# Expert outputs gathered into the residual by adding DMAs in the next stage

### Which function is being tuned?

```python
x = x + _L0_xattn_ref(_layernorm(x), ctx_1024, ...)
x = x + _L0_attn_ref(_layernorm(x), ...)
x = x + _L0_ffn_ref(_layernorm(x), ...)      # mixture of experts, K = 2 of E = 8
x = x + _L1_xattn_ref(_layernorm(x), ctx_1024, ctx_1024, mask, ...)
x = x + _L1_attn_ref(_layernorm(x), ...)
x = x + _L1_ffn_ref(_layernorm(x), ...)

def _L0_ffn_ref(x, ...):
    top_vals, idx = jax.lax.top_k(scores, K)
    xs = xt[:, None, :] * weights[:, :, None]
    for e in range(E):
        mask = (idx == e)
        h = silu(xs @ w1[e].T + b1[e])
        y = y + sum((h @ w2[e].T + b2[e]) * (xs @ w3[e].T + b3[e]) * mask, axis=1)
    return y + z                              # z: the shared expert

def _L1_xattn_ref(query, key_, value, mask, ...):
    scores = (query @ Wq.T + bq) @ (key_ @ Wk.T + bk).T / sqrt(E)
    attn = softmax(where(mask == 0, -inf, scores))
    return attn @ (value @ Wv.T + bv) @ Wo.T + bo
```

### What was edited?

The gathers move from the end of phase B to the beginning of phase C. They write to `X` itself, with `compute_op=ALU.add`, so VectorE's 16 additions are gone. For each pair of tiles GpSimd issues the two gathers of `k = 0`, waits until they have landed, and issues the two of `k = 1`. Pair 0 comes ahead of the inverse deviations of pair 0, pairs 1 to 3 behind them. VectorE waits for pair 0 ahead of its statistics, and for pairs 1 to 3 ahead of the first `stat4`. `row_of` now lives as long as the program.

```diff
 def phase_b(...):
             @block.gpsimd
                 for r in range(2):
                     pool.wait_ge(y_out[r], 16 * len(range(r, GROUPS, 2)))
                 pool.wait_ge(rows_ready, 1)
-                for t in range(TILES):
-                    for k in range(K):
-                        pool.indirect_dma_start(gathered[K * t + k], None, ys_dram,
-                                                bass.IndirectOffsetOnAxis(row_of[:, K * t + k:K * t + k + 1], 0)).then_inc(g_in[t // 2], 16)
...
                 second(GROUPS - 1)
-                for t in range(TILES):
-                    if t % 2 == 0:
-                        dve.wait_ge(g_in[t // 2], 16 * K * 2)
-                    for k in range(K):
-                        step(dve.tensor_tensor(X[:, t, :], X[:, t, :], gathered[K * t + k], ALU.add))
...
 def phase_c(...):
+                def add_expert_rows(i):
+
+                    for k in range(K):
+                        if k > 0:
+                            pool.wait_ge(added[i], 16 * 2 * k)
+                        for t in (2 * i, 2 * i + 1):
+                            n = K * t + k
+                            pool.indirect_dma_start(X[:, t, :], None, ys_dram, bass.IndirectOffsetOnAxis(row_of[:, n:n + 1], 0),
+                                                    compute_op=ALU.add).then_inc(added[i], 16)
+
                 step.restart()
+                add_expert_rows(0)
                 for r in (0, 1):
                     inverse_deviation(0, r)
+                for i in range(1, PAIRS):
+                    add_expert_rows(i)
                 iteration(0, True, False)
...
                             if nxt and name == "stat4":
+                                if isinstance(i, int) and i == 0 and r == 0:
+                                    for n in range(1, PAIRS):
+                                        dve.wait_ge(added[n], 16 * 2 * K)
                                 statistics(i + 1, r)
...
+                dve.wait_ge(added[0], 16 * 2 * K)
                 for r in (0, 1):
                     statistics(0, r)
```

More of the change, by code:

```diff
@@ L939, with phase_b @@
 ROUND_BACK, SCALE_BACK = 2, 4
-def phase_b(nc, A, X, XN3T, chosen, slot_of, xs_dram, ys_dram, xs_out, q_dram):
+def phase_b(nc, A, X, XN3T, chosen, slot_of, row_of, xs_dram, ys_dram, xs_out, q_dram):
     with ExitStack() as ctx:
@@ L970, in phase_b @@
         shift = sb("shift", [P, K * TILES])
-        row_of = sb("row_of", [P, K * TILES], I32)
         b1_of = sb("b1_of", [P, C, GROUPS])
@@ L984, in phase_b @@
         turn_ps = x2_ps[0]
-        gathered = [raw[m][:, c, :] for m in range(3) for c in range(C)] + [xs[r][:, m, :] for r in range(2) for m in range(HALF)]
         w_in = three("w_in")
@@ L1000, in phase_b @@
         rows_ready = sem("rows")
-        g_in = [sem(f"g_in{t}") for t in range(TILES // 2)]
         v_steps = sem("vsteps")
@@ L1452, with phase_c @@
 HIDDEN = -1e38
-def phase_c(nc, A, X, XN3T, prefetch):
+def phase_c(nc, A, X, XN3T, row_of, ys_dram, added, prefetch):
     with ExitStack() as ctx:
@@ L2346, in program @@
         slot_of = ctx.enter_context(nc.sbuf_tensor("slot_of", [P, TILES, K], F32))
+        row_of = ctx.enter_context(nc.sbuf_tensor("row_of", [P, K * TILES], I32))
+        added = [ctx.enter_context(nc.semaphore(f"added{i}")) for i in range(PAIRS)]
         xs_out = ctx.enter_context(nc.semaphore("xs_out"))
@@ L2355, in program @@
         phase_a(nc, A, X, XN3T, chosen, slot_of, xs_dram, xs_out)
-        phase_b(nc, A, X, XN3T, chosen, slot_of, xs_dram, ys_dram, xs_out, q_dram)
-        phase_c(nc, A, X, XN3T, prefetch)
+        phase_b(nc, A, X, XN3T, chosen, slot_of, row_of, xs_dram, ys_dram, xs_out, q_dram)
+        phase_c(nc, A, X, XN3T, row_of, ys_dram, added, prefetch)
         phase_d(nc, A, X, XN3T, q_dram, out, raw_in)
```

### What does the profiler show before the change?

How to read it: one execution, slowest core, us unless ns; L and a number is a source line. 1 busy time by engine, 2 the same in 40 slices (tenths; PEclk the granted TensorE clock), 3 DMA queues, 4 the chain that set the end, 5 groups by cost and what they waited for, 6 DMA issues and landing times. The chain is left out here.

```text
span 1865.6 us, 25430 instructions
## 1 busy us (share of the span) xinstructions
PE 1643.7 (88%) x8562; PEld 1300.2 (70%) x8562; DVE 1166.6 (63%) x2602; ACT 594.3 (32%) x1276; POOL 569.9 (31%) x417
## 2 busy tenths in 40 slices
PE   6999999999999999839888999994698885588987
PEld 2777777777777777627677888883455553587876
DVE  2445565656565656748887999994233455377772
ACT  2434343444334343312223556561000001412121
POOL 2644343534344444021111222124000001623242
PEclk9989999999999999959999999997698897699998
DMA  5220102020201010023323787883814450400000
GB/s 213 79 80 22 70 24 80 23 79 22 71 31 69 32 67 12 11 89 130 122 93 133 282 305 278 310 278 107 317 67 179 150 198 18 135 7 6 11 6 17
DMA packets 74655, 196.86 MB, mean 106 GB/s; under 512 B 7088, under 2 KB 26544, under 8 KB 67152
## 3 DMA queue, kind: packets, MB, share of 16 engines
q1 hardware_dynamic: 62512, 170.15, 25.5%
q10 hardware_dynamic: 9504, 17.31, 2.8%
q0 software_dynamic: 2560, 8.39, 1.4%
HBM read 173.02 MB, written 39.58 MB: 114 GB/s over the span
## 5 line engine op out<-in xcount | busy, mean ns | idle before, releaser
L560 POOL TENSOR_TENSOR pa_kinv<-pa_kn,pa_mhalf 128x16 f32<-128x16 f32 x64 | 186.3, 2910 | 270.9 <-DVE pa_kn L631 270.5
L698 DVE CUSTOM_DVE_ANT_0 pa_logit<-pa,pa_bias 128x257 f32<-128x257 f32 x128 | 54.0, 423 | 147.4 <-issue 146.4
L1282 POOL TENSOR_TENSOR pb_hid_lo<-pb_gated,pb_hid_hi 128x256 fp32r<-128x256 f32 x60 | 69.0, 1164 | 216.1 <-ACT pb_hid_hi L1246 215.5
L60 PE MATMUL pb<-pb_xn_hi,pb_w_lo 128*128 128x256 f32 (+1 forms) x368 | 121.7, 331 | 9.7 <-DVE pb_w_lo L1312 9.7
L1312 DVE TENSOR_TENSOR pb_w_lo<-pb_raw,pb_w_hi 128x2048 fp32r<-128x2048 f32 x51 | 124.0, 2434 | 8.4 <-ACT pb_w_hi L1192 8.4
L60 PE MATMUL pd<-pd_wgu_hi,pd_xT_lo 128*128 128x352 f32 x256 | 91.6, 358 | 36.2 <-DVE pd_xT_lo L2205 13.6
L500 ACT ACTIVATE pa_prob<-pa_logit,pa_nmax 128x257 f32<-128x257 f32 x128 | 65.4, 511 | 182.2 <-DVE pa_nmax L698 182.0
L61 PE MATMUL pb<-pb_xn_lo,pb_w_hi 128*128 128x256 f32 (+1 forms) x368 | 120.3, 327 | 0.0
L62 PE MATMUL pb<-pb_xn_hi,pb_w_hi 128*128 128x256 f32 (+1 forms) x368 | 119.9, 326 | 0.0
L1192 ACT ACTIVATE pb_w_hi<-pb_raw 128x2048 fp32r<-128x2048 f32 x51 | 97.5, 1916 | 58.0 <-PE pb L62 42.9
L60 PE MATMUL pa<-pa_wk_hi,pa_ctx_lo 128*128 128x512 f32 x256 | 109.5, 428 | 0.0
(11 more groups left out here) (373 smaller groups left out, 4361.7 us busy)
## 6 DMA issues: line engine op xcount, KB each, us to landing
pb_raw<-experts SPq DMA_DIRECT2D x51, 1024.0 KB, 6.0
pc_ctxT<-ctxT SPq DMA_DIRECT2D x8, 2056.0 KB, 11.7
pa_ctx_raw<-ctxT SPq DMA_DIRECT2D x32, 512.0 KB, 4.0
pc_keys<-ctx SPq DMA_DIRECT2D x32, 512.0 KB, 12.7
pb_q_raw<-ffn_w ACTq DMA_DIRECT2D x33, 256.0 KB, 2.8
quantised<-pb_q_turn ACTq DMA_DIRECT2D x33, 256.0 KB, 2.5
XN3T<-expert_rows SPq DMA_DIRECT2D x15, 512.0 KB, 6.4
XN3T<-b SPq DMA_DIRECT2D x15, 512.0 KB, 5.2
```

Of the source, the lines that this page charges most:

```text
L60: pe.matmul(out, ll, rh, start=start, stop=False)
L560: pool.tensor_tensor(dst, src, mhalf[0:src.shape[0], :], ALU.pow).then_inc(done, 1)
L698: dve.tensor_tensor_reduce(logit[r][:], s_ps[r][:, 0:LK], bias[:], -1.0, 3e38, ALU.add, ALU.min, nmax[r][:]).then_inc(l_ready, 1)
L1282: pool.tensor_tensor(hT[1][:, o, :], h[:, o, :], cast(hT[0][:, o, :]), ALU.subtract).then_inc(hid_lo, 1)
```

### How fast was the old version?

| | before |
|---|---|
| median of 3 runs | 1870.66 us (1864.69 to 1872.14) |
| the profiled execution | 1867.37 us, span 1865.6 us |
| TensorE busy | 1643.7 us (88%) |
| VectorE busy | 1166.6 us (63%) |
| GpSimd busy | 569.9 us (31%) |
| indirect gathers | queue q0, 2560 packets, 8.39 MB in the whole span |

### Faster or slower?

The edit saved 1.3% of the run time.

| | before | after |
|---|---|---|
| median | 1867.68 us (4 runs, 1858.98 to 1872.14) | 1841.93 us (4 runs, 1835.52 to 1845.76) |
| ratio | | 0.9865, 95% interval 0.9834 to 0.9895 |
| the profiled execution | 1867.37 us, span 1865.6 us | 1835.52 us, span 1833.7 us |

The ratio stands for 25 us, by its interval for 20 to 31 us. The page's first part after the change: VectorE has 16 instructions fewer and is busy for 12 us less; the instruction counts of the other engines are unchanged.

A forecast was written before the change was run, and what follows sets the result against it. The prediction took the border of the two stages to be bound by latency, TensorE idle for 42.07 us. Weights asked for 27 us earlier, less some 2 us of gather delay, leave 25 us: 1845 us, range 1836 to 1856.

The forecast's parts named there:

- The main mechanism: Stage border: gathers and adds leave the chain ahead of the next stage's weight requests, so the border follows the last store.
- the forecast's 25 us: Whole kernel: the gain left from weights asked for 27 us earlier, after some 2 us of delay by gathers.
- second term: Stage border: the first two gathers compete with the weight loads and delay TensorE's start by some 2 us.
- The weights are asked for 27 us earlier: Stage border: it comes right after the last store, at about 1285.5, so weight requests go out 27 us earlier.
- The first two gathers delay TensorE's start by some 2 us: Stage border: 512 KB of gathers beside 2 MB of weights landing within 9.6 us, delay taken in proportion.
- A wave is two adding gathers; it takes 6 us, eight waves follow one another, and a wave may take 9 us without cost: Next stage's start: eight waves end at about 1334, 25 us before they are needed, hidden under TensorE's weight products.
- The vector adds are no gain of their own: Stage border: the saved 11 us of VectorE adds count within the 25 us, not besides them.
- The context loads: Next stage: the gathers push these loads back; nothing was counted for it.
- The way to a slower kernel: Next stage: waves of 15 us under full queues end at 1406, 47 us late, giving 1890 us; chance of slower 0.05.

### Why was the prediction right, and where its terms were off?

Forecast were 1845 us, in a range of 1836 to 1856; measured were 1841.93 us, by the ratio 25 us (20 to 31) below the kernel before. The main mechanism was right. That the forecast's 25 us were met to the microsecond is luck, since its second term was half of what the trace shows.

**The main cause** is that the first weights of the cross attention stage are asked for earlier. Before, no engine entered that stage until sixteen gathers and the vector adds behind them were done, and the first request left 30.5 us after the last vector operation on the experts' outputs (1282.27 to 1312.81). After the change it left 3.3 us after it. TensorE's idle time at the border fell from 42.07 to 19.38 us. With the gathers moved alone, the additions still on VectorE, the idle time was 18.27 us and the kernel's ratio to before 0.9888, the gain of the change within the intervals. With the adding gathers left on the near side of the border, the idle time was 67.40 us and the kernel by its ratio 24 us slower than before.

**The weights are asked for 27 us earlier.** This step held: 30.5 - 3.3 = 27.2 us, each counted from the last vector operation.

**The first two gathers delay TensorE's start by some 2 us.** The direction held, the size did not. From the first request to TensorE's start 14.1 us passed against 9.6 us before, 4.5 us more. It is the gathers: with none it was 10.2 us, and with the first pair held back until the weights had landed 10.0 us. The estimate shared out bytes, 0.5 MB beside 2 MB, as if a byte of an adding gather weighed the same as one of a load. It weighs more than one of a plain gather: with four plain gathers in this place, 1 MB in all, 13.0 us passed. And for the same 4.20 MB the adding gathers kept the DMA engines busy for 17.4% of the stretch from 1255 to 1400 us, the plain ones in the next stage for 7.6%. So the net is 22.7 us in the trace and not the 25 us of the sum. The interval of the measured ratio, 20 to 31 us, holds both.

The gathers do not wait behind the loads: among them a gather of 256 KB took 7.9 us to land, while a mask of 128.5 KB, half as large, took 13.2 us in the loads' own queue. That the queues are served side by side is what the Trainium skill says under DMA: Bandwidth & Descriptors, SWDGE vs HWDGE vs iDMA: each DMA engine takes turns between the queues that feed it. The trace agrees, by these two landing times.

**A wave is two adding gathers; it takes 6 us, eight waves follow one another, and a wave may take 9 us without cost.** All three were off. The first two waves took 11.0 us (1281.27 to 1292.32) and 9.9 us (to 1302.22), beyond the 9 us that eight waves in a row could afford, and yet TensorE waited for none of them. The chain was misread: by its semaphore a wave waits only for the first wave of its own pair of tiles. The four gathers from 1315.59 to 1321.13 go out with 0.30 us between them, as the second wave of one pair and the first of the next. So GpSimd waits for a landing five times and not eight: once within each of the four pairs, and once behind pair 0, whose statistics it needs before it goes on. The last of the sixteen gathers was issued at 1346.58. With pair 0 held back the last landing came 5.4 us after its issue (1361.39 to 1366.8); by that, an estimate, the change's last landed at 1352, and the statistics of the next pair (`stat4`) needed it at 1358.6. From the first issue to this landing the chain took 71 us and not 48, and the margin was about 7 us and not the 25 us that I had given it. The two errors, waves too short and too many of them, worked against each other; that the gathers still stayed hidden is in part luck.

**The vector adds are no gain of their own.** This held: with plain gathers and all sixteen additions in time in which VectorE had waited for TensorE, the ratio was 0.9888, against 0.9865 without the additions, and the intervals overlap.

**The context loads.** I counted nothing for their delay, and nothing came of it: behind its first product TensorE waited for no load within 186 us, and its waits there came to 13.4 us, against 13.6 us before. Without any gathers the time was by the ratios only some 3 us lower, which the runs cannot tell from no difference, and TensorE's idle time at the border was 3.9 us shorter.

**The way to a slower kernel** needed waves of 15 us throughout. One wave came near that, with 14.1 us (1319.29 to 1333.42); the first two took 11.0 and 9.9 us and the one issued at 1337.11 took 7.6 us (to 1344.74). With 15 us for each the chain as it is, again an estimate, would have ended near 1382, 23 us behind the need at 1358.6: most of the gain would have been used up, but not the 1890 us of the forecast reached.

### What carries over to other kernels?

Where a stage ends in small transfers whose result the next stage needs late, let them cross the border, so that the next stage's loads are asked for at once. What is worth having is the earlier request; whether the additions went into the DMA or stayed on VectorE decided here only about buffers. Two more things belong to such a move. Try holding the crossing transfers back until the first loads have landed: here 10.0 instead of 14.1 us passed to the first product, though the runs do not show a shorter time (ratio 0.9831 against 0.9865, overlapping intervals), and the last gather then came 5.6 us too late for its reader. And count the waits in their chain from the semaphores, since what is left until the first reader can be far less than it looks, 7 us here and not 25.

### What did the runs show of the hardware?

An indirect gather that adds to its target is dearer than a plain one, on both sides. GpSimd spends 1.54 us on it against 0.95 us. With no loads beside them, adding gathers landed in 5.4 us (median) against 3.7 us for plain ones. Beside the loads of the next stage the adding ones landed in 4.7 to 12.0 us, median 7.9, and plain ones in medians of 6.2 to 7.1 us. The software queue, which carries the gathers, shows more packets and more engine time for the same 4.20 MB in the stretch from 1255 to 1400 us. Plain gathers at the end of the stage, before the change:

```profile
q0 software_dynamic: 1280, 4.20, 10.1%
```

Adding gathers at the same place, with 1.8 times the packets and twice the time:

```profile
q0 software_dynamic: 2304, 4.20, 20.7%
```

Adding gathers in the next stage, as in the change:

```profile
q0 software_dynamic: 2304, 4.20, 17.4%
```

Plain gathers in the next stage:

```profile
q0 software_dynamic: 1280, 4.20, 7.6%
```
